# Eight shared tiles ahead of the routed ones, in an attention and expert kernel on one core

**Trace summary.** One profiled execution on the slowest core, in us unless ns is written; L12 is line 12 of the kernel. 1 busy time (PEld: TensorE's weight loads), 2 busy tenths in 40 slices (PEclk: granted clock), 3 DMA queues, 4 the chain that ended last, 5 costly groups with the idle time before them and its releaser, 6 DMA issues.

```text
span 1202.8 us, 21673 instructions
## 1 busy us (share of the span) xinstructions
PE 1136.4 (94%) x7828; PEld 833.7 (69%) x7828; DVE 765.1 (64%) x2120; ACT 598.5 (50%) x1432; POOL 235.8 (20%) x271
## 2 busy tenths in 40 slices
PE   5989999999999999999999999999879999997984
PEld 3677786877878778787787877877546666563543
DVE  4776677877768777686777867784501111494786
ACT  5656656556576565755756657565323333331110
POOL 4212111121122221122212122110310001350111
PEclk9989999999999999999999999999989999998997
DMA  9000000000000000000000000035711110121012
GB/s 310 15 1 15 14 1 19 1 19 19 2 18 2 19 18 2 19 1 19 19 2 19 2 19 6 1 111 184 279 54 44 49 44 32 52 79 53 1 36 70
DMA packets 44231, 50.17 MB, mean 42 GB/s; under 512 B 3448, under 2 KB 39936, under 8 KB 44000
## 3 DMA queue, kind: packets, MB, share of 16 engines
q1 hardware_dynamic: 41488, 41.57, 10.7%
q0 software_dynamic: 2640, 7.21, 1.8%
HBM read 36.45 MB, written 12.32 MB: 41 GB/s over the span
## 4 chain that ended last, share of the span: by engine, by line
PE 87%; DVE 8%; issue 2%; POOL 1%; ACT 1%; DMA 1%; POOLq 0%; DVEq 0%; ACTq 0%
PE work L1667 19%; PE work L1973 10%; PE work L1761 10%; PE work L1685 10%; PE readp L1776 9%; PE memp L1798 6%; PE memp L1992 5%; PE work L1711 3%; PE work L1737 3%; PE work L1697 3%; PE work L1749 2%; PE memp L2178 1%; PE memp L1984 1%; PE work L1721 1%; DVE lnst L938 1%
## 5 line engine op out<-in xcount | busy, mean ns | idle before, releaser
L551 POOL TENSOR_TENSOR arena<-arena,ones_s 128x512 f32<-128x512 f32 x128 | 135.4, 1063 | 621.8 <-ACT arena L1296 429.3
L1667 PE MATMUL work<-arena,wqkv 128*128 128x512 f32 x512 | 240.9, 603 | 0.7 <-ACT arena L1269 0.7
L1317 ACT ACTIVATE arena<-readp,rden 64x128 f32<-64x128 f32 x448 | 162.0, 362 | 68.7 <-DVE rden L720 62.6
L1667 PEld LDWEIGHTS work<-arena,wqkv 128*128 128x128 f32 x512 | 90.0, 191 | 81.5 <-issue 76.6
L1973 PE MATMUL work<-arena 128*128 (+1 forms) x312 | 140.5, 592 | 0.6 <-issue 0.6
L726 DVE SCALAR_TENSOR_TENSOR delta<-readp,rden,arena 64x128 f32<-64x128 f32 x384 | 134.5, 350 | 9.6
L1296 ACT COPY arena<-work 128x512 f32<-128x512 f32 x128 | 74.7, 583 | 124.4 <-PE work L1667 124.0
L793 DVE SCALAR_TENSOR_TENSOR arena<-arena 128x512 f32<-128x512 f32 (+1 forms) x192 | 90.8, 508 | 62.4 <-POOL arena L551 38.4
L968 DVE TENSOR_TENSOR arena<-arena,work 128x512 f32<-128x512 f32 x39 | 26.8, 687 | 162.8 <-ACT arena L1489 162.8
L1776 PEld LDWEIGHTS readp<-mem,arena 128*128 128x128 f32 x896 | 113.0, 192 | 24.3 <-issue 23.2
L1685 PE MATMUL work<-wqkv,arena 128*128 128x128 f32 x1024 | 127.8, 278 | 0.0
(11 more groups left out here) (182 smaller groups left out, 1542.1 us busy)
## 6 DMA issues: line engine op xcount, KB each, us to landing
arena<-in_L_ffn_w_gate_up_dram SPq DMA_DIRECT2D x8, 1024.0 KB, 14.3
arena<-in_L_ffn_w_down_dram SPq DMA_DIRECT2D x8, 512.0 KB, 12.3
arena<-rows_by_expert SPq DMA_DIRECT2D x23, 128.0 KB, 2.0
outputs_by_expert<-arena POOLq DMA_DIRECT2D x23, 128.0 KB, 2.0
arena<-in_L_attn_x_dram SPq DMA_DIRECT2D x4, 512.0 KB, 5.5
wqkv<-in_L_attn_Wq_dram SPq DMA_DIRECT2D x16, 128.0 KB, 2.5
wqkv<-in_L_attn_Wk_dram SPq DMA_DIRECT2D x16, 128.0 KB, 2.5
wqkv<-in_L_attn_Wv_dram SPq DMA_DIRECT2D x16, 128.0 KB, 2.6
```

The costliest lines, as they stand in the source:

```text
L551: pool.tensor_tensor(plus1[:, qk], raw[:, qk, g], ones_s[:].to_broadcast([P, S]), ALU.add).then_inc(plus1_done[c], 1)
L1317: ins = act.activation(fromm[own(r + p), g % 2, jj + r], readp[r][o, p, 0:DK], ACT.Copy, scale=rden[o, i % 2, b:b + 1])
L1667: ins = pe.matmul(w[:], wqkv[:, m, qk, x], xT[:, x, g], start=(x == 0), stop=(x == DC - 1))
```

**Starting point.**

- median of 3 runs: 1204.02 us (1202.7 to 1204.91)
- profiled execution, its own time: 1204.57 us
- its span: 1202.8 us
- mean granted TensorE clock: 0.981
- TensorE matmul, busy: 1136.4 us (94%)
- VectorE, busy: 765.1 us (64%)
- ScalarE, busy: 598.5 us (50%)
- GpSimd, busy: 235.8 us (20%)

**Computes.**

```python
def _moe_forward(hidden_states, ...):          # 2048 rows of D = 256, E = 8 experts, F = 512, top 1
    router_logits = x @ router_w.T
    topk_vals, topk_ids = jax.lax.top_k(router_logits, 1)
    gate = sigmoid(topk_vals)
    xs = x * gate
    # per expert e: o = (silu(g) * u) @ w_down[e], with g, u = split(xs @ w_gate_up[e]);
    # a row keeps the o of its own expert
    shared = _silu_mul(x @ shared_gate_up) @ shared_down
    return routed + shared
...
x = x + _layernorm(_L0_ffn_ref(_layernorm(x), ...))
x = x + _layernorm(_L1_attn_ref(_layernorm(x), ...))
```

**Patch.** EARLY goes from six to eight, so two shared tiles move from behind the routed jobs to ahead of them. On VectorE, place_rows moves ahead of the third hidden product, and the sixteen scalings are split in two runs of eight, with the rows of the fifth and sixth tile and the fourth hidden product set between. X2_FROM goes from two to one.

```diff
-EARLY = 3 * NT // 8
+EARLY = NT // 2
...
-        X2_FROM = 2
+        X2_FROM = 1
         X2_LAG = X2_FROM + 3
...
-            def routed_rows():
-                for t in range(NT):
+            def routed_rows(t0, t1):
+                for t in range(t0, t1):
                     dve.tensor_scalar(rows[:, t], Y[:, t], lnm[:, NT + t, 0:1], gate[:, t:t + 1],
                                       ALU.subtract, ALU.mult).then_inc(xs_ready, 1)
...
                 norm_row(3, 3, 1)
                 take_ranks()
                 count_tiles()
+                place_rows()
                 hidden(2, 0)
-                place_rows()
-                routed_rows()
+                norm_row(4, 4, 0)
+                routed_rows(0, NT // 2)
+                hidden(3, 1)
+                norm_row(5, 5, 1)
+                routed_rows(NT // 2, NT)
 
             last_body(Body(H - 1), Body(H))
-            norm_row(4, 4, 0)
...
-            for n in range(3, EARLY):
+            for n in range(4, EARLY):
                 hidden(n, n % 2)
                 if n + 2 < EARLY:
                     norm_row(n + 2, n + 2, n % 2)
```

**Forecast.** The prediction took TensorE to set the pace where the change acts, at 5.83 us per tile. Gain 13.4, less 3.9 at the drain, plus 0.5, made 10.0 us net: 1194.0 us, range 1191.0 to 1198.0.

**After the run.** The kernel now needs 0.78% less time.

| | before | after |
|---|---|---|
| median of 4 runs | 1203.94 us (1202.7 to 1204.91) | 1195.01 us (1194.48 to 1195.2) |
| ratio, 95% interval | | 0.9922 (0.9908 to 0.9936) |
| profiled execution, its own time | 1204.57 us | 1194.48 us |
| its span | 1202.8 us | 1192.7 us |
| mean granted TensorE clock | 0.981 | 0.983 |

The median fell by 8.9 us; the interval of the ratio stands for a fall of 7.7 to 11.1 us. The number of instructions is the same, 21673.

What follows compares the result with a forecast made beforehand.

Steps and rivals of the forecast that it cites:

- the gain at 13.4 us: Ahead of the first routed tile: both TensorE waits go, 14.15 us, less 0.7 for the later third hidden product.
- the rows to land near 881 us: Before the routed tiles: scaling and scatter about 1.2 us early, rows landing before TensorE reaches them at about 882.8.
- The drain: VectorE's residual work behind the last hidden product: one more group, 5.1 - 1.22 = 3.9 us later, less 0.5 for one transposition.
- No more than half a microsecond: Later waits on stores and gathers move along with the gain, losing at most half a microsecond of it.
- The slower case of 1207 us: At the layer's end: extra residual group stretches the drain over 14 us, TensorE at lower clock, early rows late; chance 0.02.

**Why the prediction held, and where it was off.**

The main cause of the 8.9 us: ahead of the first routed tile TensorE used to stand idle twice, 10.2 us in all, and ran its products at a lower clock behind each wait. The first wait, 3.86 us, was for the fifth tile's normalised row, which stood on VectorE behind all sixteen scalings; the second, 6.33 us, was for the scattered rows. The new order on VectorE removes the first. Two shared tiles, 11.66 us of work that had to be done anyway, fill the time of the second. From the third gate-up product to the first routed one the changed kernel takes 35.69 us with two tiles more in it, against 37.47: 13.44 us gained. Of that, 4.07 us are given back at the end of the layer, where VectorE's residual steps (sum of routed and shared outputs, residual, norm) are now one group longer behind the last tile.

Point by point:

- The prediction put the gain at 13.4 us: the two waits with the slow products behind them, 14.15 us, less 0.7 us for a third hidden product that comes later. Measured: 13.44 us. The tile with that product took 6.55 us instead of 5.83, so 0.72 us; the product itself came 0.98 us later on VectorE.
- The scatter was to come 1.2 us sooner and the rows to land near 881 us, ahead of TensorE at 882.8. SyncE's load, which waits for all sixteen scatters, was issued 1.34 us sooner after the third gate-up product, at 879.04 us. In the kernel before, TensorE's wait ended 2.12 us behind that issue, so by an estimate from that the rows were there at about 881.2, and TensorE took the tile at 882.70 us without waiting. The margin is then some 1.5 us. By an estimate from the 1.27 us between one scatter and the next, two more tiles of rows to scatter would have brought a wait back.
- The scatter was named as the thing to be covered. GpSimd takes 16 indirect DMAs one after the other, the last record ending at 878.86 us before and 877.58 after. SyncE's load was issued 1.46 us behind that end both times. The Trainium skill (Perfetto Trace Analysis, DMA Instruction — SWDGE (GPSIMD)) says that the profile's end of such a DMA is the moment at which its descriptors are written, and not the end of its data. The trace agrees: these DMAs take 2.4 us at the median from issue to landing, so the last, started at 876.62, would have landed at about 879.0, where the load was issued.
- The drain was to end 3.9 us later, less 0.5 us for one transposition that leaves the loop: measured 4.07 and 0.46. The group of steps that moved behind the last hidden product takes 5.38 us from sum to sum (1070.38 to 1075.76) and was put at 5.1; what was left out is a wait of 0.26 us for GpSimd's part of the norm (ahead of 1073.18).
- No more than half a microsecond was to be lost to stores and gathers. VectorE now waits 1.87 us for the first gather, but has time to spare: its next hidden product still waits 1.06 us for ScalarE. TensorE's wait for a row behind it is 0.30 us and was 0.29.
- In sum 10.0 us were forecast. The stretch from the third gate-up product to the next block's first projection measured 9.83, and the two profiled executions differ by 10.09. The medians differ by 8.9, with 10.0 inside the interval of 7.7 to 11.1. No step in the code explains the 1.1 us between them: the profiled execution of the changed kernel lies 0.5 us below its median and that of the kernel before 0.6 above, and executions of one kernel differ by up to 3.1 us here.
- The slower case of 1207 us, whose sum the prediction does not give, asked for a drain over 14 us longer. It was 4.07 us longer, with the granted clock there at 0.77 instead of 0.82, and the early rows were in time.

What the prediction did not say, and the runs show, is that the parts don't add. The new order on VectorE alone, with six shared tiles, showed no gain (1204.45 against 1203.41 us, ratio 0.9994 to 1.0014), since TensorE only came sooner to the same scattered rows and waited 9.90 instead of 6.33 us for them. The two tiles with the earlier residual steps, but VectorE's old order, gave 3.6 us (1199.84 us), since the wait of 3.86 us for the fifth row stayed. All together gave 8.9. On the stretch up to the next block's first projection the order is worth 4.95 us once the scattered rows are no longer waited for, and 0.60 before. The earlier start of the residual steps (X2_FROM at one) is worth 4.87 us on that stretch: with X2_FROM put back to two, the kernel took 1199.49 us.

One expectation written before the runs was too high: VectorE's order alone was to give 1.0 to 1.5 us by the rows landing sooner. They did land 1.38 us sooner, but behind the wait of 9.90 us TensorE's first gate-up product took 4.01 us instead of 3.60 and the transpositions 1.06 instead of 0.65, so that 0.77 us went back by the end of that tile.

**What to carry to other kernels.**

Where an engine waits for a chain on other engines, move work that must be done anyway into the wait, and size it by the chain: here 11.66 us of tiles against 10.2 us of idleness and some 4 us of slow products. With one tile instead of two, a wait of about 4 us would be left, by an estimate from the 9.90 us that TensorE waited with the new order and no tile moved; no run tried it. Of two waits in a row on one engine, removing the first alone can give nothing: of the 4.95 us by which TensorE came sooner, 3.57 went into the second wait, which ended only 1.38 us sooner. Removing the second alone gave 3.6 us, and removing both 8.9. And look at what the moved work was hiding where it came from: here two late tiles covered a group of residual steps, and without starting those a tile earlier 4.87 of the 9.83 us, about half of the gain, would have been lost.

**What the runs showed of the hardware.**

In the two kernels that waited for the scattered rows, the products behind the longer wait were slow for longer. After 6.33 us of idleness the eight down products took 3.62 us, against 1.90 in a stretch without waits, and the next gate-up product its full-clock 3.60; after 9.90 us the down products took 3.62 and the gate-up product 4.01. The granted clock from 870 to 890 us was 0.83 in the kernel before and 0.74 in the one with VectorE's new order alone:

```profile
870.00:890.00 20.00, 13.67 (x45) 8.47 (x44) 1.38 (x2) 3.74 (x8) 6.73 (x8) 0.83 0.21 72
```

```profile
870.00:890.00 20.00, 10.10 (x27) 6.02 (x26) 0.69 (x1) 1.93 (x4) 6.39 (x7) 0.74 0.21 70
```

Those down products take nearly twice their time, so they ran at the lower of the clock's two levels, 1.2 and 2.4 GHz; from 882.44 to 886.82 us in the kernel before, the granted clock was 0.54. The Trainium skill (TensorE: Matmul & The Clock Gate, Part 1) says that the array's clock is set by how busy it has been, and the trace agrees: 3.62 us behind 6.33 us of idleness, against 1.90 in a stretch without waits.

The length of the wait does not settle how long the products stay slow. The twelve products that open the next block run behind the drain in every kernel, and took 7.02 to 7.92 us in the five traces, and 5.31 us further on at full clock. The changed kernel and the one with VectorE's old order had the same three waits there (1.80, 4.72 and 3.36 us), and the twelve products took 7.02 us in the first and 7.92 in the second:

```profile
1088.05 7.92 PE L2159 MATMUL work<-arena,wqkv 128*128 128x512 f32 x12 [0.74 <-ACT arena L1587]
```

Executions also differ on both sides of the change: the third gate-up product started at 847.77 to 850.06 us in the five traces, 2.3 us apart in a stretch that none of the edits touches, and from the first projection of the next block to the end they took 108.0 to 109.6 us. So differences of 1 us are better read from a stretch between these two points than from whole times.
